# Two attention layers and an expert layer: the first sequence's operands of B are split on POOL, and B's first maxima are issued ahead of A's join

### Which function is being tuned?

```python
xn = _layernorm(x)
x = x + attention_A(xn) + ffn_B(xn)

# attention_A: 16 heads of 8, causal
q, k, v = heads(Wq, bq), heads(Wk, bk), heads(Wv, bv)
scores = einsum('bhqd,bhkd->bhqk', q, k) / sqrt(8)
probs = softmax(where(causal_mask, -1e12, scores))
out = (probs @ v) @ Wm + bm

# ffn_B: attention_B on the rms norm, then experts
q = concatenate([q_nope, _rope(q_rope)])          # 16 heads of 64
k = concatenate([kv, _rope(k_rope)]); v = concatenate([kv, 0])
x = x + softmax(where(mask, q @ k.T / 8, -inf)) @ v @ Wo
out = x + shared_expert(rms(x)) + top2_of_8_experts(rms(x))
```

### What does the change do?

For the first sequence the two rope additions, the low part of the rotated B operands, the addition in kt_ and the split of it into ks1 and ks2 go from DVE to POOL, behind POOL's own norm work for the second sequence. The three act_b copies of the first B stack are issued by SP, behind its own three. POOL's zeroing of the second qsB becomes eight ACT copies of a zeroed tile. The casts identb and maskb and the high part of wvA go from DVE to ACT, and so do, in all rounds, the casts of pA (prep_a0, prep_a1). In the first round DVE takes B's low nope part and A's values of the second sequence behind the maximum of their slot instead of ahead of it, and PE issues B's first maxima unit ahead of the transpose of A's joined maxima; the two PSUM tensors change turns in that round, so that its last unit leaves the other one to the first exponent unit, which now waits for 11 maxima instead of 12.

```diff
         def gp_rlo(e, w, b):
             w.wait_ge(s_pb1, b + 1)
+            released(w, "np", b)
...
-                w.wait_ge(s_mr, 12)
+                w.wait_ge(s_mr, 11)
...
-            return EX if b == 0 and u % 2 else MX
+            return MX if b or u % 2 else EX
...  mask_pair
-                w.wait_ge(s_wa, WMASK)
+                w.wait_ge(s_mk, 2)
...  tensor engine
-                    if c < 0 and k == 6:
-                        join_max(0, n1)
                     if body:
                         exp_pair(br, c, u)
                     if n1 < NB:
                         max_pair(br, n1, u)
+                    if c < 0 and k == 6:
+                        join_max(0, n1)
...  vector engine
-                e.tensor_copy(identb[:], ident).then_inc(s_wa, 1)
...
-                e.tensor_copy(maskb[:], mask.rearrange("p (n k) -> p n k", n=2)).then_inc(s_wa, 1)
-                split(wvA[:, 0], wvA[:, 1], wv_in).then_inc(s_wa, 1)
+                low(wvA[:, 1], wv_in, 1.0, wvA[:, 0], 4).then_inc(s_wa, 1)
...
             prep_rope(0, 0)
-            gp_rope(e, w, 0, 0)
             prep_rope(0, 1)
-            gp_rope(e, w, 0, 1)
             prep_blo(0)
-            gp_rlo(e, w, 0)
             max_unit(0, 0, 0)
             prep_kk(0)
-            gp_kt(e, w, 0)
             max_unit(0, 0, 1)
             prep_v(0)
-            gp_ks(e, w, 0)
...
-                    if k == 4 and soon:
-                        prep_a1(n2)
...
-                        if soon:
+                        if soon and body:
                             prep_blo(n2)
                     if k == 6:
-                        if soon:
+                        if soon and body:
                             prep_v(n2)
...
-                    if c < 0 and k == 6:
-                        max_row(0, n1)
                     if n1 < NB and (c >= 0 or k >= 2):
                         max_unit(br, n1, u)
+                    if c < 0 and k == 6:
+                        prep_v(n2)
+                        max_row(0, n1)
                     if c == -1 and k == 5:
+                        prep_blo(n2)
                         setup_row()
...
-                        if soon:
-                            prep_a0(n2)
...  scalar engine
+            def prep_a0(b):
+                released(w, "qk", b)
+                if b >= 1:
+                    wait_a(w, b - 1)
+                e.activation(pA[:, 0], fA[:], ACT.Copy).then_inc(s_pa0, 1)
+
+            def prep_a1(b):
+                w.wait_ge(s_ra, b + 1)
+                e.activation(pA[:, 1], rA[:], ACT.Copy).then_inc(s_pa1, 1)
...
+            high(identb[:], ident, 1.0, s_mk)
...
+            high(wvA[:, 0], wv_in, 1.0, s_hi)
+            high(maskb[:], mask.rearrange("p (n k) -> p n k", n=2), 1.0, s_mk)
             prep_nope(0)
             prep_rot(0)
-            stack_b(e, w, 0, act_b, d_br[0])
...
+                    if k == 4 and soon:
+                        prep_a1(n2)
...  in round -1, slot 8, behind the experts' high parts
+                        w.wait_ge(s_wp, 1)
+                        w.wait_ge(s_qz, 1)
+                        for h in range(8):
+                            t = e.activation(qsB[1][:, h], ct2[:].bitcast(F32), ACT.Copy)
+                        t.then_inc(s_qz, 1)
...  slot 2
                             prep_qk(n2)
+                            prep_a0(n2)
...  gpsimd, behind prep_n(1)
+            gp_rope(e, w, 0, 0)
+            gp_rope(e, w, 0, 1)
+            gp_rlo(e, w, 0)
+            gp_kt(e, w, 0)
+            gp_ks(e, w, 0)
             e.memset(ksA[1][:].bitcast(F32), TWO_ONES).then_inc(s_k1[1], 1)
             e.memset(qsA[1][:].bitcast(F32), 0.0).then_inc(s_k1[1], 1)
-            e.memset(qsB[1][:].bitcast(F32), 0.0).then_inc(s_qz, 1)
...  sync
-            stack_b(e, w, 0, sync_b, d_br[0])
+            stack_b(e, w, 0, sync_b + act_b, d_br[0])
```

More of the change, by code:

```diff
@@ L185, in build @@
         s_half, s_ksi, s_wa, s_wb, s_sa = (sem(n) for n in ("s_half", "s_ksi", "s_wa", "s_wb", "s_sa"))
-        s_bv, s_qz = sem("s_bv"), sem("s_qz")
+        s_bv, s_qz, s_mk = sem("s_bv"), sem("s_qz"), sem("s_mk")
         s_v, s_g = sem("s_v"), sem("s_g")
@@ L208, in build @@
         K_H01, K_H23 = 8, 0
-        WQK, WIDB, WX, WKK, WN, WMASK, WV = range(1, 8)
+        WQK, WX, WKK, WN, WV = range(1, 6)
         WGU, REST = 3, 5
@@ L1197, in setup_experts @@
                 m, v = expert(i)
-                low(m[:, 1], v, w2, m[:, 0], 4 + i).then_inc(s_wb, 1)
+                low(m[:, 1], v, w2, m[:, 0], 5 + i).then_inc(s_wb, 1)
             def setup_row():
```

### Where does the old version spend its time?

The page is one execution under the profiler, slowest core; times in us unless marked ns, Lnnn a source line. Parts: engine busy times, 40 slices in busy tenths (PEclk is TensorE's granted clock), DMA queues, the critical chain, the costliest instruction groups (busy, mean ns, idle before and its releaser), DMA issues.

```text
span 211.0 us, 5460 instructions; the slowest of 8 cores (209.8 to 211.0 us)
## 1 busy us (share of the span) xinstructions
PE 178.4 (85%) x2264; PEld 137.7 (65%) x2264; DVE 153.3 (73%) x353; ACT 95.5 (45%) x159; POOL 77.3 (37%) x94
## 2 busy tenths in 40 slices
PE   0548397876797999899999979999998999988984
PEld 0447375643584766688776768667776867767974
DVE  6689899697986876887889787666694134566781
ACT  3131225002654355558346445853555776755330
POOL 8379608459261387027155200230020230015200
PEclk9999859699999999999999999999999999999999
DMA  5974792300592200940320192000000010000001
GB/s 115 293 217 90 182 252 63 87 3 3 120 189 79 74 4 3 225 86 4 101 53 3 32 224 52 3 4 2 3 0 5 6 28 3 0 3 0 0 28 50
DMA packets 18312, 14.19 MB, mean 67 GB/s; under 512 B 5984, under 2 KB 14624, under 8 KB 18288
## 3 DMA queue, kind: packets, MB, share of 16 engines
q1 hardware_dynamic: 17728, 12.80, 25.6%
q10 hardware_dynamic: 432, 0.79, 1.3%
q0 software_dynamic: 128, 0.26, 0.4%
HBM read 3.68 MB, written 0.52 MB: 20 GB/s over the span
## 4 chain that ended last, share of the span: by engine, by line
PE 56%; DVE 21%; ACT 8%; POOL 5%; issue 4%; DMA 3%; SPq 1%; DVEq 0%; ACTq 0%; POOLq 0%
PE ps L380 16%; PE psm L380 12%; PE pse L380 12%; PE psv L380 10%; DVE R L966 5%; ACT PT L1389 3%; DMA qsB<-pB 3%; PE ps L477 2%; SPq L330 1%; ACT OT L1400 1%; POOL tc_ L266 1%; PE ps L555 1%; POOL pB L271 1%; DVE rt L1054 1%; DVE tc_ L937 1%
## 5 line engine op out<-in xcount | busy, mean ns | idle before, releaser
L966 DVE TRANSPOSE_TENSOR_REDUCE R<-psm 128x32 f32<-128x1024 f32 x42 | 52.3, 1246 | 16.2 <-PE psm L380 15.9
L1389 ACT ACTIVATE PT<-pse 128x1024 f32<-128x1024 f32 x42 | 43.0, 1024 | 27.9 <-PE pse L380 27.9
L380 PE MATMUL psm<-qsB,ks 63*128 63x512 f32 (+1 forms) x144 | 23.0, 426 | 1.6 <-DVE R L966 1.6
L380 PE MATMUL pse<-qsB,ks 64*128 64x512 f32 (+1 forms) x144 | 23.2, 427 | 0.0
L349 POOL TENSOR_TENSOR hT<-th,cbs 128x512 f32<-128x512 f32 x6 | 7.7, 1281 | 33.2 <-ACT cbs L1449 29.0
L380 PE MATMUL pse<-identb,maskb 64*128 64x256 bf16 x128 | 12.8, 278 | 4.9 <-ACT PT L1389 2.5
L1400 ACT ACTIVATE OT<-psv 128x512 f32<-128x512 f32 x16 | 9.6, 597 | 16.0 <-PE psv L380 16.0
L380 PEld LDWEIGHTS psm<-qsB,ks 63*128 63x128 f32 (+1 forms) x144 | 12.3, 188 | 4.5 <-DVE R L966 2.5
L380 PE MATMUL ps<-xs,wqx 128*128 128x256 f32 x72 | 12.6, 321 | 2.8 <-DVE wqx L1155 2.8
L380 PE MATMUL psm<-identb,maskb 64*128 64x256 bf16 x128 | 12.7, 278 | 2.2 <-DVE R L966 2.0
L380 PEld LDWEIGHTS ps<-xs,wqx 128*128 128x128 f32 x72 | 10.6, 217 | 4.6 <-DVE xs L909 3.0
(11 more groups left out here) (257 smaller groups left out, 411.0 us busy)
## 6 DMA issues: line engine op xcount, KB each, us to landing
qsB<-pB SPq DMA_DIRECT2D x21, 256.0 KB, 5.2
qsA<-pA SPq DMA_DIRECT2D x22, 64.0 KB, 2.0
ksA<-pA SPq DMA_DIRECT2D x22, 64.0 KB, 2.0
qsB<-pB ACTq DMA_DIRECT2D x3, 256.0 KB, 4.2
tables<-in_tables SPq DMA_DIRECT2D x1, 640.0 KB, 9.7
hT<-in_folds SPq DMA_DIRECT2D x1, 576.0 KB, 8.0
xs<-in_x SPq DMA_DIRECT2D x2, 256.0 KB, 6.4
out<-zz SPq DMA_DIRECT2D x4, 128.0 KB, 1.8
```

The lines of the kernel that those rows point to most:

```text
L380: return e.matmul(o, l, r, start=start, stop=stop, skip_group_check=True)
L966: e.tensor_reduce(red, max_bank(b, u)[:].rearrange("p i (c q) -> p (i c) q", q=32), AX.X, ALU.max, apply_transpose=True).then_inc(s_mr, 1)
L1389: e.activation(PT[g % 4], exp_bank(b, u)[:], ACT.Exp, scale=(8.0 ** -0.5, 0.125)[br]).then_inc(s_pt, 1)
```

### How long did it take before?

| what | value |
|---|---|
| time of the timed runs | 213.02 us, median of 3 |
| the profiled execution | 212.78 us, span of its slowest core 211.0 us |
| PE, DVE, ACT, POOL busy | 178.4, 153.3, 95.5, 77.3 us |
| PE, DVE busy from 20 to 40 us | 13.21, 17.69 us; granted clock 0.80 |
| PE, DVE busy from 40 to 60 us | 15.45, 17.54 us; granted clock 0.95 |
| PE, DVE busy from 100 to 120 us | 19.66, 17.10 us; granted clock 1.00 |
| POOL zeroes the second qsB | 3.51 us from 20.89 us on |
| last copy of the second sequence into qsB | issued at 57.42 us, lands 6.67 us later |

### What was predicted before the run?

DVE was taken to bound the start, PE the remainder from about 60 us. B's first unit 4.2 us earlier and a 1 us gap gave about 5 us in front, some 4.5 at the end: 208.5 us, range 206.3 to 211.5.

### What happened to the run time?

New time over old: 0.9945, so faster.

The changed kernel takes 211.85 us (median of 19 runs) beside 213.02 us before; the ratio is 0.9945 with a 95% interval of 0.9927 to 0.9964. It is faster by 1.2 us, where 4.5 us had been forecast. The profiled execution of the changed kernel took 212.89 us, the slowest of its 19, while that of the kernel before took 212.78 us. So single moments of it are read together with those of the experiments.

What follows compares the result with a forecast made beforehand.

Steps and rivals of the forecast that it cites:

- DVE bounds the start, and what is won there reaches the end: From about 14 to 51 us DVE has hardly any gap; bringing the first sequence's last maximum forward moves the PE-bound remainder forward.
- the forecast's 33: First sequence: A's maxima should end at about 33 us.
- mostly idle up to 40 us: Start of the kernel: PE mostly idle up to 40 us, nearly full from about 60 us on.
- the stack would land near 34 us: First B stack: its last copy lands about 5.2 us after its issue, near 34 us.
- the issuing time that the forecast counted: First B stack: SP alone issues its six copies at 0.6 us.
- all of DVE's work would shift along: Second sequence's chain (kt_, additions, low part, copies) shifts with DVE and POOL.
- one gap less: Ahead of B's first reduction: DVE loses one more gap of 1 us.
- The rival that had been named: B's stack lands only at about 38 us, POOL's second-sequence work moves back: 214.5 us; slower by over 0.5%: chance 0.04.
- the forecast's 34 us for B's first unit: B's first maxima unit on PE starts at 34 us instead of 38.3, 4.2 us earlier.
- the loss that the forecast had allowed for: From front to end of the kernel: of about 5 us won in front, some 4.5 reach the end.

Runs made afterwards that it cites:

- the variant that left all transfers as they were: The changed kernel with DVE's low nope part of the second sequence moved behind bias row, A's join and first rope product; 210.79 us.
- the two transfer edits: The changed kernel with three of the first B stack's six copies issued by ACT and A's second-sequence stack issued only after its landing; 210.24 us.
- all three edits: The changed kernel with ACT issuing three first-B-stack copies, A's next stack held until its landing, and DVE's low nope part behind rope; 209.61 us.

### Why the forecast of a gain was right and its size wrong

**Right: DVE bounds the start, and what is won there reaches the end.** DVE's busy time fell from 153.3 to 146.7 us, and A's last maximum was reduced at 31.1 instead of 37.0 us (medians of the cores: 31.4 and 37.6), sooner than the forecast's 33. Nine kernels, the kernel before, the changed one and seven variants of them, show how far a gain goes through. Between the kernel before and the fastest variant B's second reduction comes 4.0 us earlier (43.6 to 39.6) and the kernel is 3.5 us faster against the runs measured beside it (213.16 to 209.61). On 71 of the 72 cores of these kernels the span ends 166.3 to 167.2 us behind the start of that reduction, 166.4 in the median with the old order of work and 166.9 with the new. So what is won up to there reaches the end, but for about 0.5 us.

**A reading that was off, without harm.** The forecast called PE mostly idle up to 40 us. From 20 to 40 us it was busy for 13.21 of the 20 us in the kernel before, at a granted clock of 0.80.

**Wrong: the stack would land near 34 us.** This is the step that failed. The forecast took 5.2 us from the last issue to the landing, a median over the copies of all of the kernel's B stacks, and it took 8.98 us on the slowest core. The last copy was issued at 28.90 us, as forecast, so the whole miss lies in this term: the first B unit started at 37.9 us there, and at 36.8 in the median over the cores. PE stood idle for 6.93 us before it, DVE for 7.54 us: the 6.6 us that DVE had been relieved of turned into a wait. That late landing is the main cause of the small gain. With three of the six copies issued by ACT again the kernel took 210.63 us instead of 211.85, and with that and A's next stack held back until B's had landed, 210.24 us. That is 1.6 of the 3.35 us by which the gain fell short. With the work on DVE that waits for the landing moved as well it was 209.61 us, or 2.2 of the 3.35.

**Why it was late.** Two reasons, neither of them the issuing time that the forecast counted. First the rate: the changed order fills the lower half of the partitions with three copies and then the upper half, and with that order the DMA engines moved 200 GB/s, against 279 to 295 when both halves were filled at once; the kernel before, with SP issuing all six in that order, fell to 203 to 215 GB/s. With one queue and the halves in turn the rate was 240 GB/s and the first B unit started at 35.1 us, against 36.8 in the changed kernel and 36.0 in the variant that left all transfers as they were. Why the order sets the rate no run shows. The Trainium skill, page "DMA: Bandwidth & Descriptors", section "Issuing engines are not separate DMA queues", says that issuing from several engines saves only the sequencer's own issuing time. The runs agree once both halves are filled together: the unit started at 35.1 us with one queue and at 35.0 with two. Second, A's twelve copies for the second sequence: because DVE, ACT and POOL were ready sooner they were issued from 30.0 us on instead of 32.5, now beside a stack that was still under way. Held back, with nothing else changed, they let the first B unit start at 35.3 us, 0.7 to 1.5 us sooner by the same two kernels, and the kernel took 211.13 us, whose interval all but touches that of the changed kernel.

**Wrong as well: that all of DVE's work would shift along.** The forecast had seen the new order in front of B's first reduction as one gap less. But in the first round DVE's low nope part of the second sequence needs an ACT copy into pB, and ACT may write pB only once the stack's copies have read it. The landing thus also holds up everything that stands behind that step in DVE's queue: bias row, join and rope product, 2.2 us with the step itself. B's second reduction therefore followed 6.4 us behind the start of B's first unit instead of 5.1, which took back 1.3 of the 1.7 us by which that unit was earlier. With the low nope part moved behind the rope product it was 5.3 us, and the kernel took 210.79 us.

**The rival that had been named** was a stack at 38 us that pushed the second sequence's stack back as well and left the time at 214.5. The landing came as late as that on the slowest core, but the time was 211.85. The second stack was issued from 54.2 us on on the slowest core of either kernel, and in the medians over the cores from 53.5 before and 53.1 after: it moved no later.

**What stays open.** With the two transfer edits and the low nope part moved the time is 209.6 us, 1.1 above the 208.5 of the forecast. The time is that of the slowest core, and the forecast's 34 us for B's first unit was met on two of the eight cores only, with 33.8 and 34.0 us and spans of 205.7 and 205.8 us. On the slowest, with 207.2 us, the stack had landed at 34.4 us and the unit started at 35.2: PE, at 1.2 GHz from 25 to 34 us and without a gap, was not done with the work ahead of it. So there the lower clock cost 0.8 us. The other cores whose clock fell as early have spans of 205.8 to 206.6 us, so a low clock alone does not make a core the slowest. The part behind B's second reduction, longer by 0.5 us, is about the loss that the forecast had allowed for (5 us in front, 4.5 at the end); its cause was not looked for.

### What carries over to other kernels?

When work is taken off the engine that sets the pace, ask next which transfer had slack only because of that engine, and price its landing from the stretch where it will lie, with whatever else is then issued: not from a median over the kernel. A transfer also holds the buffer it reads; in an in-order queue, put the step that waits for that buffer behind those that do not. And a change that looks like one of queues may be one of the order of the copies.

### What did the runs show of the hardware?

- With the DMA engines busy without a gap (share 0.99 to 1.09 on the slowest cores), the same six copies of 256 KB moved at 197 to 215 GB/s when the copies into one half of the partitions came first and at 238 (one queue) to 295 GB/s (two queues) when the halves were mixed. From 29 to 30 us the medians over the eight cores were 204 and 216 with one half first, 248 with one queue and the halves in turn, 258 and 295 with two queues. A full share alone does not tell the rate. The kernel before, with all six copies on SP and one half first, took 213.03 us beside 212.98, so where there is slack it is free.
- A transfer's wait ends later than its bulk: with A's stack held back the DMA engines were 3 to 14% busy from 34 to 35 us, and the waits for the stack ended at 35.0 to 36.2 us.
- After PE had stood idle from 31 us on, its granted clock fell to 0.50 of full speed, that is 1.2 GHz, and stayed there from 34 to 43 us in the profiled core of the changed kernel. The first B unit's six matmuls took 1.65 us there and 0.99 on core 5, which was at 2.4 GHz. The second reduction, which DVE's own work sets there, followed 6.4 us behind the start of that unit on both, so at this place the low clock cost nothing. It cost where PE had no gap: with all three edits A's last maximum was reduced from 33.38 us on on the core at 1.2 GHz from 25 to 34 us, and from 30.36 on core 5 at 2.4 GHz.
